# Extra TensorE matmuls in light steps of a selective scan, into the PSUM bank of the next dt*u*B

**Profiler page.** One profiled execution on the slowest core, in us unless ns is written; L12 is line 12 of the kernel. 1 busy time (PEld: TensorE's weight loads), 2 busy tenths in 40 slices (PEclk: granted clock), 3 DMA queues, 4 the chain that ended last, 5 costly groups with the idle time before them and its releaser, 6 DMA issues.

```text
span 1810.4 us, 38027 instructions; the slowest of 8 cores (1797.8 to 1810.4 us)
## 1 busy us (share of the span) xinstructions
PE 1415.5 (78%) x10593; PEld 797.6 (44%) x10593; DVE 1660.3 (92%) x1623; ACT 1340.2 (74%) x2437; POOL 1043.3 (58%) x1075
## 2 busy tenths in 40 slices
PE   5977676778877788787878787888887676787678
PEld 2443343334444444444544444444554444444443
DVE  6467999999999899998999898989999999999996
ACT  5488789898678788888678787787777565566543
POOL 3322588885476877777575878778443444434310
PEclk9988799898989889888989888888988776776687
DMA  9646355665533343452624334343422110210201
GB/s 160 104 79 117 69 93 95 101 104 108 106 65 59 57 88 76 70 105 47 127 39 82 65 68 71 83 75 73 81 52 45 31 47 16 56 42 10 76 4 47
DMA packets 94621, 131.01 MB, mean 72 GB/s; under 512 B 33108, under 2 KB 57940, under 8 KB 94420
## 3 DMA queue, kind: packets, MB, share of 16 engines
q0 software_dynamic: 36528, 73.84, 28.2%
q1 hardware_dynamic: 57892, 54.73, 10.3%
HBM read 179.30 MB, written 23.07 MB: 112 GB/s over the span
## 4 chain that ended last, share of the span: by engine, by line
PE 38%; DVE 21%; issue 15%; ACT 12%; POOL 10%; DMA 2%; DVEq 1%; ACTq 0%; POOLq 0%; SPq 0%
DVE hl L1401 14%; PE psY L859 7%; PE psG L714 7%; PE psX L838 6%; PE psG L767 5%; ACT da L1135 5%; DVE hm L1413 4%; PE psG L730 3%; PE psG L821 3%; DVE st L1304 2%; POOL mb L525 2%; DMA weff<-w_x 2%; POOL l L525 2%; PE psG L779 2%; ACT L1135 1%
## 5 line engine op out<-in xcount | busy, mean ns | idle before, releaser
L1401 DVE TENSOR_TENSOR_SCAN hl<-da,psX 128x512 bf16<-128x512 f32 x1024 | 1177.8, 1200 | 82.0 <-ACT da L1135 40.6
L1135 ACT ACTIVATE da<-dtt,pa 128x512 f32<-128x512 f32 x1024 | 716.7, 720 | 276.4 <-DVE hl L1401 273.9
L838 PE MATMUL psX<-diagB,wT 128*128 128x128 bf16 x4096 | 404.7, 233 | 298.9 <-DVE hl L1401 279.6
L838 PEld LDWEIGHTS psX<-diagB,wT 128*128 128x128 bf16 x4096 | 297.3, 104 | 456.5 <-issue 383.5
L1413 DVE TENSOR_TENSOR hm<-hl,crep 128x2048 bf16<-128x2048 bf16 x256 | 341.3, 1333 | 0.2 <-DVE hl L1401 0.2
L859 PE MATMUL psY<-hm,ident_sb 128*128 128x512 bf16 x1024 | 321.8, 445 | 0.0
L714 PE MATMUL psG<-hT,win 128*128 128x512 bf16 x896 | 247.4, 426 | 0.9 <-ACT zst L1054 0.8
L519 POOL TENSOR_TENSOR cacc<-cacc,lnb 128x512 f32<-128x512 f32 x144 | 202.4, 1406 | 21.4
L478 POOL TENSOR_TENSOR dtt<-dtt,sp 128x512 f32<-128x512 f32 x64 | 91.7, 1433 | 163.8 <-ACT sp L1119 163.5
L516 POOL TENSOR_SCALAR lnb<-craw,wcol 128x512 f32<-128x512 f32 x144 | 128.6, 893 | 79.0 <-ACT tails L1037 69.0
L845 PE MATMUL psX<-cb,ident_sb 128*128 128x1 bf16 x1536 | 153.4, 169 | 4.0 <-POOL cb L504 4.0
(11 more groups left out here) (180 smaller groups left out, 1827.9 us busy)
## 6 DMA issues: line engine op xcount, KB each, us to landing
win<-w_in POOLq DMA_DIRECT2D x112, 256.0 KB, 5.0
wdt<-w_dt POOLq DMA_DIRECT2D x64, 256.0 KB, 4.2
wxr<-w_x POOLq DMA_DIRECT2D x26, 512.0 KB, 5.9
xr<-x SPq DMA_DIRECT2D x20, 512.0 KB, 6.2
d_sz<-zst SPq DMA_DIRECT2D x64, 128.0 KB, 2.4
szl<-d_sz SPq DMA_DIRECT2D x64, 128.0 KB
y<-fb SPq DMA_DIRECT2D x13, 512.0 KB, 3.4
d_yg<-ygs SPq DMA_DIRECT2D x48, 128.0 KB, 2.2
```

The source lines that it names most:

```text
L838: mm = e.matmul(psX[g % NX][:, q * 128:(q + 1) * 128], wT[:, p * CH + q * 128:p * CH + (q + 1) * 128], diagB[:, s * CH + q * 128:s * CH + ...
L1135: e.activation(da[:, b:b + CH], dtt[:, p * CH:(p + 1) * CH], AF.Exp, scale=pa[:, it * 16 + s:it * 16 + s + 1]).then_inc(ac_da.sem, ac_da.u ...
L1401: e.tensor_tensor_scan(hl[:, q * CH:(q + 1) * CH], da[:, b:b + CH], psX[g % NX][:, 0:CH], 0.0, ALU.mult, ALU.add).then_inc(v_ss.sem, v_ss. ...
```

**Starting point.**

- time, median of 3 (lowest to highest): 1807.01 us (1802.84 to 1844.73)
- the profiled execution: 1812.05 us
- its span on the slowest core (all cores): 1810.4 us (1797.8 to 1810.4)
- VectorE busy: 1660.3 us (92%)
- TensorE busy: 1415.5 us (78%)
- ScalarE busy: 1340.2 us (74%)
- GpSimd busy: 1043.3 us (58%)
- mean granted TensorE clock of that core: 0.861
- scans L1401: 1024 of 1200 ns, 1177.8 us

**Task.**

```python
# per core: one batch row, L = 2048, D_MODEL = 1024, D_INNER = 2048, D_STATE = 16, D_CONV = 4
x, z = jnp.split(layernorm(inputs) @ W_in, 2, axis=-1)
x = silu(causal_depthwise_conv(x, conv_w) + conv_b)
dt_in, Bm, Cm = jnp.split(x @ W_x, [D_MODEL, D_MODEL + D_STATE], axis=-1)
dt = softplus(dt_in @ W_dt + b_dt)
A = -exp(A_log)
# selective scan over time, for each of 2048 x 16 states:
#   x_t = exp(dt_t * A) * x_{t-1} + dt_t * B_t * u_t ;  y_t = sum_s x_t * C_t + u_t
y = selective_scan(x, dt, A, Bm, Cm, 1)
h = inputs + layernorm((y * silu(z)) @ W_out)
idx = argmax(log_softmax(logits) + gumbel(u))
out = h + layernorm(layernorm(h) @ W[idx] + b[idx])
```

**Change tried.**

`pe_work` estimates TensorE's work in each scan step from the schedule, when the program is built. Before the dt*u*B of step g + 4, `pe_fill` takes the last three steps, their assumed length and their work (fills already added included), and where the work is below 0.6 of the length adds up to three matmuls of the identity with 512 columns of the weight tile wbc. They write the bank that the matmuls of dt*u*B, which come right behind them, overwrite, and nothing reads them. They need no wait of their own: the bank is free since scan g, for which TensorE has waited already. 157 are added in chunk 0 and 77 each in chunks 1 and 2; chunk 3 gets none.

```diff
--- before.py
+++ after.py
@@ -1,3 +1,4 @@
+import math
 import numpy as np
 from contextlib import ExitStack
 import concourse.bass as bass
@@ -29,6 +30,7 @@
 NWX = 2
 NDA = 4
 LAG = 6
+FILL = 0.6
 
 
 class Sig:
@@ -956,6 +958,40 @@
             ps = pe_open(e, "mask")
             e.matmul(ps[:, 0:8], ones1[:], maskb[:], start=True, stop=True).then_inc(pe_g.sem, pe_g.up("mask"))
 
+        work = tables.setdefault("work", {})
+        near = []
+
+        def pe_fill(e, g):
+
+            c, it, s = cis(g)
+            step = 1.12 + (1.2 if s % GW == 0 else 0.6 if s == GW + 1 else 0.0)
+            near.append([step, work.get(g, 0.0)])
+            del near[:-3]
+            short = FILL * sum(a for a, b in near) - sum(b for a, b in near)
+            k = max(0, min(3, math.ceil(short / 0.22))) if full and (c < LASTC or it > 12) else 0
+            near[-1][1] += 0.22 * k
+            for i in range(k):
+                e.matmul(psX[(g + NX) % NX][:, 0:CH], ident[:], wbc[:, 0:CH], start=True, stop=True)
+
+        def pe_work(c, it, s):
+
+            g = G(c, it, s)
+            w = 0.4 + (0.1 if c > 0 else 0.0)
+            w += 1.0 if g >= LAG and (g - LAG) % GW == 0 else 0.0
+            o = [(it - 12) * 16 + s - 7 - h for h in range(2)]
+            w += 1.75 * sum(c < LASTC and i >= 0 and i % 5 == 0 and i // 5 < 8 for i in o)
+            w += 1.75 * ((g in dt_time) + (g in z_time) + (g in xz_time))
+            w += 0.4 * ((g in crep_time) + (g - 6 in ln_time) + (g - 7 in ln_time) + (s == 9 and it < 15))
+            if c < LASTC and it == 15 and s >= 6 or c > 0 and it == 0 and s < 6:
+                w += 0.4
+            w += 1.3 * (c < LASTC and it == 14 and s in (3, 4, 7, 8))
+            if c > 0:
+                w += 1.75 * (it in (1, 4, 7, 10) and s in (3, 5, 7, 9))
+                w += 0.4 * (it in (2, 5, 8, 11) and s in (12, 13))
+                w += 1.95 * (it in (2, 5, 8, 11) and s == 15 or it in (3, 6, 9, 12) and s == 1)
+            w += 0.44 * (g >= G(LASTC, 14, 10))
+            work[g] = w
+
         def tensor_program(e):
             e.wait_ge(ld_id.sem, ld_id.of("id"))
             for r in range(4):
@@ -984,7 +1020,9 @@
                 pe_dbu(e, g)
             for g in range(NG):
                 e.wait_ge(v_ss.sem, v_ss.of("scan", g))
+                pe_work(*cis(g))
                 if g + NX < NG:
+                    pe_fill(e, g)
                     pe_dbu(e, g + NX)
                 if g >= LAG and (g - LAG) % GW == 0:
                     for i in range(GW):
```

**Outcome.** Change in run time: -0.32%.

The changed kernel takes 1799.8 us (median of 17 runs) against 1805.6 us for the kernel before (17 runs): a ratio of 0.9968, 95% interval 0.9959 to 0.9976, or 5.8 us.

What follows compares the result with a forecast made beforehand. VectorE was taken to bound the kernel, so a faster TensorE saves only VectorE's idle time. 1807 us minus 9 (waits for TensorE) minus 2 (waits for ScalarE) plus 4 (delayed dt*u*B) gave 1800 us, range 1788 to 1811.

Steps and rivals of the forecast that it cites:

- VectorE bounds the kernel, so TensorE can only give back VectorE's idle time: In the scan steps: VectorE, one scan of 1200 ns plus products per step, sets the time; faster TensorE saves only its idle time.
- the sum: Whole kernel: 1807 us before, minus 9 and 2 us of waits, plus 4 us of delay, gives 1800 us.
- A third of 26 us of waits for TensorE comes back, 9 us: Before scans, VectorE's waits for TensorE, without the first scans' and last chunk's, are about 26 us; about 9 us is saved.
- the 11.3 us wait at the start: VectorE's wait for TensorE before the first scans, 11.3 us, which no extra matmul precedes, so it was left out.
- 2 us of ScalarE's waits come back: Before scans VectorE waits 40.6 us for ScalarE's decays; 2 us saved, where ScalarE itself was held up by TensorE.
- the 11 us forecast from waits: Before scans: 9 us of VectorE's waits for TensorE plus 2 us of its waits for ScalarE were to be saved.
- Extra matmuls delay dt*u*B behind heavy steps, 4 us: In chunks with extra matmuls: these make dt*u*B late behind a heavy step, which loses 4 us.
- The rival that the kernel gets slower, to 1816 us: The clock stays, and extra matmuls at the lower level add waits for dt*u*B: 1816 us; no separate chance given.
- Long gaps stay, since an extra matmul starts only when a scan has ended: On TensorE: extra matmuls shorten short gaps but leave gaps of some 3.5 us, in which VectorE itself stands.
- The last chunk doesn't move: Chunk 3, clock 0.76 but VectorE busy 422 of 428 us, was to keep its time.

**Why the prediction was right in its size and missed part of the path.**

The prediction was 1800 us, 7 us less than before; measured were 1799.8 us, a ratio of 0.9968 (0.9959 to 0.9976), which is 5.8 us. The main cause is TensorE's clock: the extra matmuls raise the granted clock from 0.879 to 0.907, by their columns. With the same 342 matmuls in the same places, one column wide, the clock was 0.880 and the ratio to the kernel before 0.9999 (0.9968 to 1.0030), and the mean span of a core 1798.7 us instead of 1793.5. From one column to 512 the stretch of the scans in the traces got 4.1 us shorter: 2.6 us because VectorE's products (the multiplications of four scans' results by C) take less time, nearly all of it in chunk 0, and 1.4 us because VectorE is idle less before its scans.

- *VectorE bounds the kernel, so TensorE can only give back VectorE's idle time.* Half right. VectorE's scans stayed at 1200 ns. But its busy time isn't fixed: the products of chunk 0 went from some 85.5 us to 83.2, mean of eight cores. They take 1.19 us alone and up to 2.3 when they start just behind an add of GpSimd's convolution, and at the product followed in the traces a faster TensorE changed which of the two comes first. This was the step left out of the sum. With extra matmuls in chunk 0 alone a core took 2.8 us less, and some 2 us of chunk 0's gain in the trace were products. With GpSimd's convolution cut to 8 columns there, chunk 0 gained 0.5 us from the extra matmuls instead of about 3.

- *A third of 26 us of waits for TensorE comes back, 9 us.* The size was about right. From one column to 512, the waits for TensorE before the scans went from 38.0 to 30.7 us a core (mean of eight), 7.3 us, and as the 11.3 us wait at the start is in both numbers, that is 7.3 of 26.7.

- *2 us of ScalarE's waits come back.* Wrong, in sign. They rose from 39.3 to 44.9 us, by 5.6. In one scan of chunk 2, on seven of the eight cores, the same wait of some 2.2 us only changed its releaser. The rest lies mostly in chunk 0, where a later scan of the same channel tile takes the wait over. VectorE on core 0, with one column and then with 512:

```profile
420.17 2.32 DVE L1439 TENSOR_TENSOR_SCAN hl<-da,psX 128x512 bf16<-128x512 f32 x2
423.85 2.33 DVE L1439 TENSOR_TENSOR_SCAN hl<-da,psX 128x512 bf16<-128x512 f32 x2 [1.36 <-PE psX L840]
...
429.61 3.44 DVE L1439 TENSOR_TENSOR_SCAN hl<-da,psX 128x512 bf16<-128x512 f32 x3
```

```profile
416.57 4.55 DVE L1439 TENSOR_TENSOR_SCAN hl<-da,psX 128x512 bf16<-128x512 f32 x4
...
426.02 3.44 DVE L1439 TENSOR_TENSOR_SCAN hl<-da,psX 128x512 bf16<-128x512 f32 x3 [2.07 <-ACT da L1173]
```

  The wait of 1.36 us for TensorE is gone, and the stretch takes 9.45 us instead of 9.44. The scan at its end needs a decay that ScalarE starts 7.24 us after an earlier one in both traces, since activations and two table loads for other tiles lie between. Mean of eight cores, the first wait went from 0.72 us to 0 here and the second from 1.01 to 2.07. So of the 11 us forecast from waits 1.4 us stayed as idle time saved: all idle time before the scans went from 78.2 to 76.8 us.

- *Extra matmuls delay dt*u*B behind heavy steps, 4 us.* No run measured this term by itself. Scan by scan, some 3 scans a core that waited for nothing with one column wait for TensorE with 512, by 1.9 us in all, and any such cost is already inside the net 7.3 us. That makes the term about half of what the sum had. The rival that the kernel gets slower, to 1816 us, is out. The sum of 7 us came out right in part by luck, because terms missed in both directions: the waits gave less, the products more.

- *Long gaps stay, since an extra matmul starts only when a scan has ended.* Right. The kernel after still shows a gap of 2.95 us and behind it eight matmuls in 3.43 us that take 1.89 us at the full clock. In chunk 0 the time at the lower level went from 98 to 56 us, and the part of it that set in behind gaps of over 2.5 us was 41 us in both.

- *The last chunk doesn't move.* It rested on a wrong statement that chunk 3 gets no extra matmul; 31 lie in its last tiles. From one column to 512 chunk 3 went from 393.2 to 392.3 us. Those 31 alone took a core's mean span from 1799.7 to 1798.6 us, which is no less than with 342 of one column, and the median not at all (1.0007, 0.9998 to 1.0017), so whether they bring anything isn't shown. The 45.5 us behind the last scan are the same in both kernels on every core that ran at the full clock there.

What stays open: why the phase of VectorE and GpSimd in chunk 0 falls well for the extra matmuls. The traces show the mechanism at one product, and two kernels with and four without extra matmuls of full width in chunk 0 agree to about half a microsecond in the products' sum, but a kernel with another order of GpSimd's work could land on the other side. Open too is the 1.0 ± 0.4 us that the kernel with one-column matmuls takes less than the kernel before.

**What to carry to other kernels.**

A clock that is 3% higher on an engine that doesn't set the pace is worth the waits it ends, and only where no other wait lies close behind: here 7.3 us fewer waits for TensorE left 1.4 us less idle time, as VectorE only came sooner to scans whose decays were no earlier. Ask of each wait who would release it next, and which wait follows it before the stretch is over. And the busy time of the engine that bounds the kernel can move too: where VectorE and GpSimd meet, 0.4 us of delay can decide which of them goes first, and cost another microsecond.

**What the runs showed of the hardware.**

A product of two bf16 tensors on VectorE takes 1.19 us alone, 1.37 us 0.4 us behind the start of a GpSimd operation of 0.70 us, and 2.27 us just behind the start of its add. Beside several GpSimd operations of two tensors in a row, near the end of chunk 0, it takes up to 3.57 us. GpSimd's add takes 1.27 us alone and 2.06 when the product is ahead.

The 0.81 of the clock record, beside 1.00 and 0.50, was unexpected. It stood on cores 0 and 1, 2 and 3, and 4 and 5 of the kernel before, for about 232, 385 and 132 us, each pair at a time of its own, and for some 30 us on four cores, all of one die, in each of six other traces, ahead of the first scan. In it eight matmuls behind the last scan took 2.27 us on core 1, where the kernel after took 1.89. The Trainium skill, "TensorE: Matmul & The Clock Gate", Part 1, "Seeing it yourself", describes a limit of 13/16 of the clock, 81.2%, that a die enters once three of its cores run dense matmuls. The value agrees with the record; that it comes for a whole die agrees with the four-core cases and not with the pairs here, and the measurement decides.
